# Splitting the down rows with GpSimd's transfers and a ScalarE negation instead of a ScalarE copy and a VectorE subtraction

## The diff under test

The raw ring and its SyncE loads go. GpSimd's DMA queue loads each down row twice from memory: a transfer from float32 into the fp32r high slot, which rounds, and, after ScalarE has written L = -H, a transfer that adds the row to L. At most four of each kind are in flight, and the rounding transfers are issued three rows ahead. The GpSimd program brings rows 0 to 15, then clears its class queries, then brings rows 16 to 31. VectorE's 30 and GpSimd's 2 subtractions go; ScalarE's copy becomes a negation of the same shape at the same place; the two gate multiplications of GpSimd move to VectorE, ahead of the third item of gates.

```diff
@@ -191,31 +191,45 @@
 class DownRing:
 
 
-    RAWS, SLOTS = 3, 16
+
+    SLOTS, IN_FLIGHT, AHEAD = 16, 4, 3
 
     def __init__(self, core, source, sb):
         self.source = source
-        self.RAW = sb("d_raw", [P, self.RAWS, D])
         self.H = sb("d_high", [P, self.SLOTS, D], F32R)
         self.L = sb("d_low", [P, self.SLOTS, D], F32R)
-        self.loaded = [core.sem(f"d_loaded{n}") for n in range(self.RAWS)]
-        self.highs, self.lows, self.used = core.sem("d_highs"), core.sem("d_lows"), core.sem("d_used")
-
-    def load(self, sp, c):
-        if c >= self.RAWS:
-            sp.wait_ge(self.lows, c - self.RAWS + 1)
-        sp.dma_start(self.RAW[:, c % self.RAWS], self.source[c]).then_inc(self.loaded[c % self.RAWS], 16)
-
-    def high(self, act, c):
-        act.wait_ge(self.loaded[c % self.RAWS], 16 * (c // self.RAWS + 1))
+        self.highs = [core.sem(f"d_highs{n}") for n in range(self.IN_FLIGHT)]
+        self.lows = [core.sem(f"d_lows{n}") for n in range(self.IN_FLIGHT)]
+        self.negated, self.used = core.sem("d_negated"), core.sem("d_used")
+
+    def round_in(self, pool, c):
+        if c >= self.IN_FLIGHT:
+            pool.wait_ge(self.highs[c % self.IN_FLIGHT], 16 * (c // self.IN_FLIGHT))
         if c >= self.SLOTS:
-            act.wait_ge(self.used, c - self.SLOTS + 1)
-        act.copy(self.H[:, c % self.SLOTS], self.RAW[:, c % self.RAWS]).then_inc(self.highs, 1)
-
-    def low(self, dve, c):
-        dve.wait_ge(self.highs, c + 1)
-        dve.tensor_tensor(self.L[:, c % self.SLOTS], self.RAW[:, c % self.RAWS],
-                          self.H[:, c % self.SLOTS].bitcast(F32), ALU.subtract).then_inc(self.lows, 1)
+            pool.wait_ge(self.used, c - self.SLOTS + 1)
+        pool.dma_start(self.H[:, c % self.SLOTS], self.source[c]).then_inc(self.highs[c % self.IN_FLIGHT], 16)
+
+    def negative(self, act, c):
+        act.wait_ge(self.highs[c % self.IN_FLIGHT], 16 * (c // self.IN_FLIGHT + 1))
+        act.activation(self.L[:, c % self.SLOTS], self.H[:, c % self.SLOTS].bitcast(F32), ACT.Copy, scale=-1.0).then_inc(self.negated, 1)
+
+    def add_in(self, pool, c):
+        if c >= self.IN_FLIGHT:
+            pool.wait_ge(self.lows[c % self.IN_FLIGHT], 16 * (c // self.IN_FLIGHT))
+        pool.wait_ge(self.negated, c + 1)
+        pool.dma_start(self.L[:, c % self.SLOTS], self.source[c], accum_op=ALU.add).then_inc(self.lows[c % self.IN_FLIGHT], 16)
+
+    def bring(self, pool, chunks):
+        for c in chunks:
+            if c == chunks[0]:
+                for n in range(c, c + self.AHEAD):
+                    self.round_in(pool, n)
+            if c + self.AHEAD in chunks:
+                self.round_in(pool, c + self.AHEAD)
+            self.add_in(pool, c)
+
+    def wait_split(self, pe, c):
+        pe.wait_ge(self.lows[c % self.IN_FLIGHT], 16 * (c // self.IN_FLIGHT + 1))
 
     def part(self, c, a):
         r = slice(a * P, (a + 1) * P)
@@ -764,7 +778,7 @@
             if i + 1 < HEADS:
                 query(i + 1)
             if i % 2 and i < HEADS - 1:
-                down.high(act, i // 2)
+                down.negative(act, i // 2)
         value(0)
         probability(HEADS - 1)
         value(1)
@@ -777,13 +791,13 @@
         value(3)
         act.wait_ge(self.sums, 1)
         act.copy(self.CH[r, 0:T], self.CC[r, 0:T]).then_inc(self.sums_h, 1)
-        down.high(act, HEADS // 2 - 1)
+        down.negative(act, HEADS // 2 - 1)
         value_high(0)
         for h in range(HEADS):
             if h + 1 < HEADS:
                 value_high(h + 1)
             if h % 2:
-                down.high(act, HEADS // 2 + h // 2)
+                down.negative(act, HEADS // 2 + h // 2)
             if h < 2:
                 value(h + 4)
             if HEADS + stream.SLOTS + h < U_UP:
@@ -837,8 +851,6 @@
                 self.stream.low(dve, u)
             if i == HEADS - 1:
                 maximum(i)
-            if i and i % 2 == 0:
-                down.low(dve, i // 2 - 1)
         r = slice(0, HEADS)
         dve.wait_ge(self.class_done, HEADS)
         dve.tensor_reduce(self.CM[r, 1:2], PS[r, self.CS, 0:T], AX.X, ALU.max, negate=True).then_inc(self.class_bias, 1)
@@ -852,8 +864,6 @@
         dve.wait_ge(self.sums_h, 1)
         dve.tensor_tensor(self.CL[r, 0:T], self.CC[r, 0:T], self.CH[r, 0:T].bitcast(F32), ALU.subtract).then_inc(self.sums_l, 1)
         scale_values(0)
-        dve.wait_ge(down.lows, HEADS // 2 - 1)
-        down.low(dve, HEADS // 2 - 1)
         value_low(0)
         for h in range(HEADS):
             if h + 1 < HEADS:
@@ -862,13 +872,9 @@
                 value_low(h + 1)
             if HEADS + self.stream.SLOTS + h < U_UP:
                 self.stream.low(dve, HEADS + self.stream.SLOTS + h)
-            if h % 2 and h < HEADS - 3:
-                down.low(dve, HEADS // 2 + h // 2)
-        down.low(dve, HEADS - 2)
         for f in range(DC):
             dve.wait_ge(self.out_done, f + 1)
             dve.tensor_tensor(HT[:, f], HT[:, f], PS[:, self.O + f, 0:TP], ALU.add).then_inc(self.added, 1)
-        down.low(dve, HEADS - 1)
 
     def tensor(self, pe):
         core, stream = self.core, self.stream
@@ -1062,7 +1068,7 @@
         PS, XH, XL = core.PS, core.XH, core.XL
 
         def down_products(c):
-            pe.wait_ge(down.lows, c + 1)
+            down.wait_split(pe, c)
             if c >= 2:
                 pe.wait_ge(self.silus, c - 1)
             split_product(pe, PS[:, self.H + c % 2, 0:TP], [(*down.part(c, a), XH[:, a], XL[:, a]) for a in range(DC)]).then_inc(down.used, 1)
@@ -1230,7 +1236,7 @@
                 sums(*heads[c - 1])
             silu(c)
             if len(heads) <= c < len(heads) + self.SPLIT_EARLY:
-                down.high(act, next(highs))
+                down.negative(act, next(highs))
         act.wait_ge(self.gc_done, 1)
         act.copy(self.GC[:, :], PS[:, self.G + 1, 0:ROWS]).then_inc(self.gc_in, 1)
         silu(self.LEAD - 1)
@@ -1244,14 +1250,12 @@
             if c % 2 == 0 and LATE <= self.next_late(c) < UNITS:
                 stream.high(act, self.next_late(c))
             for n in highs:
-                down.high(act, n)
+                down.negative(act, n)
                 break
 
     def vector(self, dve):
-        core, down = self.core, self.down
+        core = self.core
         PS, HT = core.PS, core.HT
-        lows = iter(range(self.down.SLOTS + self.SPLIT_EARLY, ROWS))
-
 
         dve.wait_ge(self.class_q_set, 1)
         dve.wait_ge(self.q_in, KH)
@@ -1364,6 +1368,12 @@
         last.then_inc(self.firsts, 1)
         dve.wait_ge(self.firsts, 1)
         dve.tensor_scalar(self.BEYOND[:, 0:c], self.IDX[:, 0:c], float(ROWS), None, ALU.is_ge).then_inc(self.firsts, 1)
+        dve.wait_ge(self.marked, 1)
+        dve.tensor_tensor(self.CHOSEN[:, 0:c], self.CHOSEN[:, 0:c], self.CAND[:, 0:c], ALU.mult).then_inc(self.marked, 1)
+        dve.wait_ge(self.firsts, 2)
+        dve.wait_ge(self.marked, 2)
+        dve.tensor_tensor(self.CHOSEN[:, 0:c], self.CHOSEN[:, 0:c], wide(self.BEYOND[:, 0:c][:, :, :, None], [P, c, TOPK, TOPK]),
+                          ALU.mult).then_inc(self.picked, 1)
         for i in range(2, self.ITEMS_AHEAD):
             choose_outer(i)
             choose_inner(i)
@@ -1394,12 +1404,6 @@
                                   ALU.subtract).then_inc(self.w_low, 1)
             for n in self.halves(c):
                 choose_inner(n // 2) if n % 2 else choose_outer(n // 2)
-            if c == 1:
-                dve.wait_ge(down.lows, down.SLOTS + self.SPLIT_EARLY)
-            if c:
-                for n in lows:
-                    down.low(dve, n)
-                    break
             if c % 2 and LATE <= self.next_late(c - 1) < UNITS:
                 self.stream.low(dve, self.next_late(c - 1))
         for f in range(DC):
@@ -1412,15 +1416,6 @@
     def gpsimd(self, pool):
         pool.wait_ge(self.norm.centred, 1)
         pool.memset(self.QCM[:, :, :], 0.0).then_inc(self.class_q_set, 1)
-        c = self.CLS
-        pool.wait_ge(self.marked, 1)
-        pool.tensor_tensor(self.CHOSEN[:, 0:c], self.CHOSEN[:, 0:c], self.CAND[:, 0:c], ALU.mult).then_inc(self.pool_chain, 1)
-        pool.wait_ge(self.firsts, 2)
-        pool.wait_ge(self.pool_chain, 1)
-        pool.tensor_tensor(self.CHOSEN[:, 0:c], self.CHOSEN[:, 0:c], wide(self.BEYOND[:, 0:c][:, :, :, None], [P, c, TOPK, TOPK]),
-                           ALU.mult).then_inc(self.picked, 1)
-        for n in range(self.SPLIT_EARLY):
-            self.down.low(pool, self.down.SLOTS + n)
 
 
 def build_program():
@@ -1466,18 +1461,8 @@
                 for u in range(stream.RAWS, U_UP + stream.RAWS):
                     stream.load(sp, u)
                     if u == stream.READY:
-                        down.load(sp, 0)
                         experts.sync_keys(sp)
-                    c = (u - stream.RAWS) // 2 - 1
-                    if u % 2 and 1 <= c < down.SLOTS:
```

(11 more changed lines are left out.)

## The computation

```python
h = state_space_tokens(...)                       # 256 tokens + 1 class token, D = 512, one set per core
h = h + attention(layernorm(h))                   # 16 heads of 128: q, k, v, softmax, w_o
q = (layernorm(h) @ Wq)                           # 4 heads, 2 x 64
s1, i1 = top_k(q1 @ keys1, 8); s2, i2 = top_k(q2 @ keys2, 8)      # 128 keys each
final_scores, pk = top_k(s1[..., None] + s2[..., None, :], 8)     # 8 of 4096 experts per head
hidden = silu(einsum('btd,bthkd->bthk', x, e_down[final_indices])) * relu(final_scores)
out = einsum('bthk,bthkd->btd', hidden, e_up[final_indices])
```

## The kernel as it stood

| | |
|---|---|
| time, median of 3 (lowest to highest) | 377.88 us (375.45 to 377.96) |
| profiled execution: span of the slowest core | 376.5 us (8 cores: 370.9 to 376.5) |
| busy: TensorE, VectorE, ScalarE, GpSimd | 79%, 74%, 62%, 3% |
| chain of waits, share by engine | TensorE 56%, ScalarE 15%, VectorE 14%, issue 10%, DMA 3% |
| one step of the experts stage in the chain, 285 to 340 us | 3.6 us, of it 1.74 us up matmuls and 1.45 us down matmuls |
| VectorE's subtraction of a down row (L217), in all | 30 of 0.69 us, 103 to 325 us |
| GpSimd's subtraction of a down row | 2 of 1.7 and 2.3 us |
| ScalarE's rounding of a down row (L213) | 32 of 0.61 us |
| a down row's load, issue to landing | 3.6 us, 256 KB |
| busy share of the 16 DMA engines, 300 to 330 us | 0.47, at 150 GB/s |

### One profiled run, no edit

How to read it: one execution, slowest core, us unless ns; L and a number is a source line. 1 busy time by engine, 2 the same in 40 slices (tenths; PEclk the granted TensorE clock), 3 DMA queues, 4 the chain that set the end, 5 groups by cost and what they waited for, 6 DMA issues and landing times.

```text
span 376.5 us, 7765 instructions; the slowest of 8 cores (370.9 to 376.5 us)
## 1 busy us (share of the span) xinstructions
PE 297.1 (79%) x2464; PEld 267.6 (71%) x2464; DVE 279.4 (74%) x589; ACT 234.6 (62%) x599; POOL 11.9 (3%) x19
## 2 busy tenths in 40 slices
PE   0122404697899999999789898899879999999975
PEld 0111304596788888877778897899869999998865
DVE  3999899566566766671566566778999988878973
ACT  0799995353576665562444543479867978769610
POOL 0000000400000000000000000000510000000000
PEclk9999999999699999999879999999999999999999
DMA  7100000008545353441155544000023455313302
GB/s 190 73 1 0 0 0 4 3 2 221 200 148 189 108 193 123 138 152 74 57 161 203 171 165 143 27 1 2 1 57 86 140 182 181 112 57 111 114 3 56
DMA packets 13255, 36.25 MB, mean 96 GB/s; under 512 B 1440, under 2 KB 2592, under 8 KB 13216
## 3 DMA queue, kind: packets, MB, share of 16 engines
q1 hardware_dynamic: 13216, 35.76, 30.2%
HBM read 35.23 MB, written 0.53 MB: 95 GB/s over the span
## 4 chain that ended last, share of the span: by engine, by line
PE 56%; ACT 15%; DVE 14%; issue 10%; DMA 3%; DVEq 0%; ACTq 0%; SPq 0%
PE psum L94 32%; PE psum L1123 9%; PE psum L901 4%; ACT m_z L483 4%; ACT m_angle L473 3%; DVE e_v L1295 3%; PE psum L1142 3%; PE psum L880 2%; DVE e_v L1300 2%; DMA w_raw<-weights 2%; PE psum L525 2%; ACT e_v L1203 2%; PE psum L562 2%; ACT w_high L173 2%; DMA m_inputs<-mix 1%
## 5 line engine op out<-in xcount | busy, mean ns | idle before, releaser
L1203 ACT ACTIVATE e_v<-e_second,e_first 128x128 f32<-128x128 f32 x224 | 68.6, 393 | 0.0
L1295 DVE SCALAR_TENSOR_TENSOR e_v<-e_v,e_tau 128x512 f32<-128x512 f32 x64 | 48.8, 781 | 8.9 <-ACT e_v L1203 8.3
L1123 PE MATMUL psum<-e_w,w_raw 128*128 128x258 f32 x224 | 53.4, 381 | 0.0
L94 PE MATMUL psum<-x_high,w_high 128*128 128x258 f32 x176 | 52.2, 297 | 0.0
L94 PE MATMUL psum<-x_low,w_high 128*128 128x258 f32 x176 | 50.4, 286 | 0.0
L94 PE MATMUL psum<-x_high,w_low 128*128 128x258 f32 x176 | 50.3, 286 | 0.0
L178 DVE TENSOR_TENSOR w_low<-w_raw,w_high 128x1024 fp32r<-128x1024 f32 x34 | 41.5, 1225 | 11.2 <-ACT w_high L173 11.2
L1123 PEld LDWEIGHTS psum<-e_w,w_raw 128*128 128x128 f32 x224 | 40.4, 190 | 4.6
L173 ACT CAST w_high<-w_raw 128x1024 fp32r<-128x1024 f32 x34 | 35.4, 1047 | 8.2 <-DMA w_raw<-weights 7.3
L94 PE MATMUL psum<-x_high,d_high 128*128 128x258 f32 x128 | 39.8, 311 | 0.0
L94 PEld LDWEIGHTS psum<-x_high,w_high 128*128 128x128 f32 x176 | 33.8, 192 | 7.2 <-issue 6.8
(11 more groups left out here) (230 smaller groups left out, 687.6 us busy)
## 6 DMA issues: line engine op xcount, KB each, us to landing
w_raw<-weights SPq DMA_DIRECT2D x50, 512.0 KB, 3.5
d_raw<-down_rows SPq DMA_DIRECT2D x32, 256.0 KB, 3.6
out<-tokens SPq DMA_DIRECT2D x4, 129.0 KB, 2.9
m_inputs<-mix SPq DMA_DIRECT2D x1, 259.0 KB, 3.5
e_keys<-keys SPq DMA_DIRECT2D x2, 128.0 KB, 4.6
constants<-consts SPq DMA_DIRECT2D x1, 96.5 KB, 3.3
```

What stands on the lines that cost most here:

```text
L94: last = pe.matmul(out, w, v, start=start and n == 1, stop=stop and n == 3 * len(terms))
L1123: last = pe.matmul(o, stream.raw(u, part, f), self.WF[:, c % self.WS], start=start, stop=stop)
L1203: made = act.activation(self.V[:, i % self.VS, h, r], self.S2[:, y * KH + h], ACT.Identity, bias=self.S1[:, y * KH + h, rg * self.RG + r:r ...
L1295: dve.scalar_tensor_tensor(a, a, self.TAU[:, y * KH + h:y * KH + h + 1], a, ALU.is_ge, ALU.mult).then_inc(self.kept, 1)
```

## Measured

Change in run time: -1.1%.

| | before | after |
|---|---|---|
| median of the runs (lowest to highest) | 376.97 us (375.45 to 377.96, 4 runs) | 372.95 us (371.93 to 373.90, 4 runs) |
| ratio, 95% interval | | 0.9889, 0.9845 to 0.9934 |
| profiled execution: spans of the 8 cores | 370.9 to 376.5 us | 362.4 to 370.7 us |
| busy: TensorE, VectorE, ScalarE, GpSimd | 79%, 74%, 62%, 3% | 81%, 70%, 64%, 14% |

The account below looks back on a forecast made before the run. The prediction took different engines to bound the kernel by stage: TensorE, a VectorE-ScalarE-TensorE chain in the output stage, VectorE from 259 to 285 us, then TensorE. 377.9 - 3.5 - 2 + 1 gave 373.4 us, range 367 to 381 us.

Parts of the forecast that it names:

- in the query, key and score stage TensorE sets the pace: From 75 to 170 us TensorE sets the pace, and VectorE's subtractions of down rows there cost nothing.
- six of eight rows lie on the path: Output stage, 183 to 220 us: removing about 0.6 us from some six of eight subtractions gives back 3 to 4 us.
- in the first part of the experts stage 2 us: From 259 to 285 us: slowing and VectorE subtractions go, two gate multiplications arrive; the sum is 2 us gained.
- GpSimd's subtractions no longer slowing VectorE: Between 259 and 285 us: three gate operations took 4.12 us beside GpSimd's subtractions, 2.07 us without; 2 us of slowing goes.
- VectorE's own: Between 259 and 285 us: two subtractions on VectorE, 0.68 us each, go, for 1.2 us.
- the multiplications that came: Between 259 and 285 us: two 128x512 gate multiplications arrive on VectorE and cost about 1.3 us.
- VectorE was said to set the pace to 285 us: From 259 to 285 us VectorE sets the pace; from 285 to 340 us TensorE does, at 3.6 us a step.
- the transfers fit: A row's two transfers, some 4 us each, and the negation fit in the four steps before its product, 14 us.
- 1 us lost to GpSimd's issuing beside VectorE: GpSimd's issuing of transfers beside VectorE was taken to cost 1 us of the gain.

## Afterwards

### Why the prediction came true, and where its terms were off

The kernel got faster by 4.0 us (376.97 to 372.95 us; by the interval of the ratio 2.5 to 5.8 us), where a gain of 4.5 us, to 373.4 us, had been forecast. The main cause is the output stage, 57.6 us before and 54.0 us after, on all eight cores: there VectorE's subtraction of a down row stood between its subtraction of a weight unit and its scaling of the head's values, on the way to TensorE, and 0.6 us went with each of six rows. With eight instructions of the same shape put back at those places of the changed kernel the stage took 57.6 us and the kernel 375.99 us, beside 373.31 us for a changed kernel that only left the adding transfers out.

- Said: in the query, key and score stage TensorE sets the pace, and the subtractions cost nothing. It holds: 73.8 us before and after.
- Said: in the output stage six of eight rows lie on the path, 3 to 4 us. It holds, 3.6 us. The part of it that the forecast left unsaid is that the place costs, not the work: in the kernel before, with the same subtractions moved to where VectorE waited for ScalarE, the stage took 54.0 us as well and the kernel 374.53 us against 378.78 us.
- Said: in the first part of the experts stage 2 us, of it 2 us from GpSimd's subtractions no longer slowing VectorE, 1.2 us from VectorE's own, less 1.3 us for the multiplications that came. The sum is right: cores whose clock stayed at 2.4 GHz took 90.8 us before and 88.8 us after from the first to the last down product. But two of its terms were mis-sized and made up for each other, which is luck. The slowing was put at 2 us, from three operations (4.12 us instead of 2.07), and an addition beside them (2.10 us instead of 1.22) was left out; together 2.9 us in the trace of before. VectorE's own subtractions were put at 1.2 us and measured 0.45 us: with fourteen instructions of their shape put back in the changed kernel such cores took 89.2 to 89.3 us. The step behind that failed: VectorE was said to set the pace to 285 us, and it did so only to the first up product at 277 us, and for 0.45 us once more behind it. With the multiplications alone moved, and GpSimd still subtracting, VectorE took 7.5 us from its comparison to the first gate weights, as before, against 5.95 us in the changed kernel: 1.5 us of the slowing stayed, and the multiplications took 1.4 us.
- On that slowing, the Trainium skill, page "SBUF — State Buffer", section "SBUF: two separate sides", says that VectorE and GpSimd share one pair of ports, held for a whole instruction, also where a VectorE operation has two SBUF inputs and GpSimd reads SBUF. By that rule a two-input operation waits for GpSimd's arithmetic to end; the traces agree, with 1.57 us instead of 0.69 for a multiplication of 128x512 beside a GpSimd subtraction of 1.59 us. A comparison with one input was held as well, at 0.83 us instead of 0.20.
- Said: the transfers fit, at some 4 us each, in the four steps before a row's product. They landed in 5.3 and 4.8 us, and it holds: TensorE sat at 3.6 us a step. Without the adding ones no stage behind the first column sum was shorter by more than 0.1 us.
- Said: 1 us lost to GpSimd's issuing beside VectorE. This term failed: there is nothing of it. VectorE's operations beside four issues of 0.9 to 1.0 us had their usual 0.69 to 1.22 us, and the kernel without 32 of the 64 transfers was no faster (373.31 us, beside 372.95 us for the changed one in another set of runs).
- The same page of the Trainium skill has a rule that points the other way round, in the same section: GpSimd's queue has its descriptors written by GpSimd, and VectorE holding the ports can keep it from writing them. Nothing here waited for that, with a row split four steps ahead; what it adds to the landing times no run here shows.

The stages of the profiled executions add up to 3.6 + 2.3 = 5.9 us, somewhat more than the timed 4.0 us and at the edge of its interval. The later runs speak for the larger number. With the adding transfers alone left out the kernel took 373.31 us beside 379.52 us for the kernel before, and with the fourteen instructions put back in the experts stage, which can't be faster than the changed one by this reasoning, 372.55 us beside 378.78 us: 6.2 us each time, and 6.2 and 7.4 us by the mean of the eight cores. The changed kernel and these two lie at 372.6 to 373.3 us; it is the kernel before that took 376.97 us in the first set and 378.8 to 379.5 us in the other two. Why its first four runs were shorter was not settled. So the forecast of 373.4 us met the time of the changed kernel closely, in part by luck: the 1 us taken off for GpSimd's issuing does not exist, and it started from 377.9 us for the kernel before.

A further 1.2 us ahead of the column sums, in the two first traces (27.1 and 25.9 us), was mostly scatter: four kernels that start as the changed one does had 25.9 to 27.1 us there, four that start as before 27.0 to 28.1 us.

### What to carry to other kernels

Small work for a later stage costs its full time where it stands between two steps of a chain that crosses engines, and nothing in the same engine's wait for another: look in the timeline for the idle time of that engine first, since moving two lines of the order gave the same 3.6 us as two new transfers a row. Arithmetic on GpSimd beside VectorE has its price on VectorE, here 2.9 us for 6.6 us of GpSimd's work; GpSimd's issuing of transfers had none. And a sum of small terms should be tested term by term: here one was 0.8 us too large and another 0.9 us too small.

### What the runs showed of the hardware that was not expected

The end of the experts stage, from the last down product to the last up product, takes either 26.7 or 28.4 us, in the kernel before on five and three cores, in the changed one on four and four. The difference is TensorE's clock. The changed kernel's core 7 and core 5 (start, us, engine, line, operation, idle before):

```profile
350.40 1.91 PE L1129 MATMUL psum<-e_w,w_raw 128*128 128x258 f32 x8
354.34 0.63 PE L1148 MATMUL psum<-constants,e_v 128*128 128x128 f32 x4 [2.04 <-DVE e_w L1392]
354.80 3.45 PE L1129 MATMUL psum<-e_w,w_raw 128*128 128x258 f32 x8
```

```profile
347.43 1.91 PE L1129 MATMUL psum<-e_w,w_raw 128*128 128x258 f32 x8
351.37 0.63 PE L1148 MATMUL psum<-constants,e_v 128*128 128x128 f32 x4 [2.04 <-DVE e_w L1392]
351.84 1.91 PE L1129 MATMUL psum<-e_w,w_raw 128*128 128x258 f32 x8
```

Behind the same wait of 2.04 us for VectorE the same eight matmuls took 3.45 us on one core and 1.91 us on the other. The granted clock of the one was 0.62 over 354 to 358 us, that of the other 1.00: part of that stretch was spent at 1.2 GHz instead of 2.4. What TensorE did just before is the same in both, so these rows do not say why one clock fell. The dip costs 1.7 us here, and the profiled executions of all eight kernels had it on two to seven of their cores. In the kernel before the slowest core did not have it and in the changed one it did, so differences under 1% between slowest cores are better read by stages. Near the first up product such a dip cost 1.1 to 1.2 us in the kernel before, on four cores, and 0.6 to 0.8 us in the changed one, on three.
